# Three passes of two tiles' fills, taken in turns over two PSUM banks

## The edit

The three passes of the two tiles' fills alternate between the two banks: low by high for tile 0, then for tile 1, high by low for both, high by high for both. The waits for the scaled banks go with the first pass of each tile. The number of matmuls, their operands and the counts of the semaphores stay.

```diff
-            def fill(G, par, j, b, y):
-                high = maps_high[:, par, j * P:(j + 1) * P]
-                low = maps_low[:, par, j * P:(j + 1) * P]
+            def fill(G, par, duo, b, banks, scaled_first=None):
+
+
                 cols = slice(b * COLS, (b + 1) * COLS)
-                nc.tensor.matmul(y[:, :], low, filter1_high[:, cols], start=True, stop=False)
-                nc.tensor.matmul(y[:, :], high, filter1_low[:, cols], start=False, stop=False)
-                nc.tensor.matmul(y[:, :], high, filter1_high[:, cols], start=False,
-                                 stop=True).then_inc(inner_ready, 1)
+                at = [slice((duo * 2 + a) * P, (duo * 2 + a + 1) * P) for a in range(2)]
+                for a in range(2):
+                    if scaled_first is not None:
+                        pe.wait_ge(fill_scaled, scaled_first + a)
+                    elif not positive(G) and a:
+                        pe.wait_ge(maps_low_ready, 1)
+                    nc.tensor.matmul(banks[a][:, :], maps_low[:, par, at[a]], filter1_high[:, cols], start=True, stop=False)
+                for a in range(2):
+                    nc.tensor.matmul(banks[a][:, :], maps_high[:, par, at[a]], filter1_low[:, cols], start=False, stop=False)
+                for a in range(2):
+                    nc.tensor.matmul(banks[a][:, :], maps_high[:, par, at[a]], filter1_high[:, cols], start=False,
+                                     stop=True).then_inc(inner_ready, 1)
 
             def group(G, par, more1, more2):
                 pe.wait_ge(maps_low_ready if positive(G) else first_low_ready, G + 1)
                 for step in range(STEPS):
                     duo, i = step // S_FILLS, step % S_FILLS
-                    for a in range(2):
-                        if positive(G * STEPS + step):
-                            pe.wait_ge(fill_scaled, G * (TILES * S_FILLS) + (step * 2 + a - 1))
-                        if not positive(G * STEPS + step) and a:
-                            pe.wait_ge(maps_low_ready, 1)
-                        fill(G, par, duo * 2 + a, i, s_banks[a])
+                    if positive(G * STEPS + step):
+                        fill(G, par, duo, i, s_banks, G * (TILES * S_FILLS) + (step * 2 - 1))
+                    else:
+                        fill(G, par, duo, i, s_banks)
                     if positive(G * STEPS + (step - 1)):
                         pe.wait_ge(chain_added, (G * STEPS + (step - 1)) * (2 * UNIT_H))
-                    for a in range(2):
-                        fill(G, par, duo * 2 + a, S_FILLS + i, v_banks[step % 2 * 2 + a])
+                    fill(G, par, duo, S_FILLS + i, v_banks[step % 2 * 2:step % 2 * 2 + 2])
```

## The program it belongs to

```python
def _cin_forward(inputs, filters):
    x0 = inputs
    prev = inputs
    outs = []
    for W in filters:
        z = jnp.einsum('bhd,bmd->bhmd', x0, prev)
        b, h, m, d = z.shape
        z = z.reshape(b, h * m, d)
        cur = jnp.einsum('bpd,pn->bnd', z, W[0])
        cur = jax.nn.relu(cur)
        prev = cur
        outs.append(cur)
    result = jnp.concatenate(outs, axis=1)
    return jnp.sum(result, axis=-1)
...
z = _L0_rec_ref(e, L0_rec_filter_0, L0_rec_filter_1)   # e: 1024 x 32 fields x 32
h = jnp.concatenate([z, dense_ctx], axis=1)
h = jnp.maximum(h @ W_top1 + b_top1, 0.0)
h = jnp.maximum(h @ W_top2 + b_top2, 0.0)
y = h @ W_top3
```

## Baseline

| | before |
|---|---|
| median of 3 runs | 1720.88 us (1719.58 to 1720.91) |
| profiled execution, its own time | 1721.33 us |
| its span | 1719.6 us |
| PE busy | 1678.3 us (98%) |
| DVE busy | 1539.1 us (90%) |
| ACT busy | 1413.8 us (82%) |
| POOL busy | 1414.7 us (82%) |
| chain that ended last | PE 95%, POOL 3%, issue 1% |

### Its profile

One profiled execution on the slowest core, in us unless ns is written; L12 is line 12 of the kernel. 1 busy time (PEld: TensorE's weight loads), 2 busy tenths in 40 slices (PEclk: granted clock), 3 DMA queues, 4 the chain that ended last, 5 costly groups with the idle time before them and its releaser, 6 DMA issues.

```text
span 1719.6 us, 35333 instructions
## 1 busy us (share of the span) xinstructions
PE 1678.3 (98%) x7163; PEld 1334.2 (78%) x7163; DVE 1539.1 (90%) x4457; ACT 1413.8 (82%) x4710; POOL 1414.7 (82%) x1174
## 2 busy tenths in 40 slices
PE   2999999999999999999999999999999999999998
PEld 1788888888888888888888888888888888888883
DVE  3899999999999999999999999999999999999982
ACT  2788888888888888888888888888888888888882
POOL 7688888988998898898898888889889867656664
PEclk9999999999999999999999999999999999999999
DMA  4565666566566566566566656656656656565540
GB/s 103 129 149 130 143 147 139 135 146 150 127 147 157 121 150 156 124 147 148 132 141 146 143 134 143 150 127 149 160 119 149 153 128 141 143 136 133 143 87 0
DMA packets 121831, 232.36 MB, mean 135 GB/s; under 512 B 17784, under 2 KB 39608, under 8 KB 121801
## 3 DMA queue, kind: packets, MB, share of 16 engines
q0 software_dynamic: 42736, 120.74, 38.7%
q1 hardware_dynamic: 78242, 110.57, 19.9%
q10 hardware_dynamic: 823, 0.75, 0.1%
HBM read 107.22 MB, written 8.26 MB: 67 GB/s over the span
## 4 chain that ended last, share of the span: by engine, by line
PE 95%; POOL 3%; issue 1%; DVE 0%; ACT 0%; DMA 0%; POOLq 0%; DVEq 0%
PE inner L911 27%; PE inner L913 27%; PE inner L912 27%; PE maps_sum L854 3%; PE maps_sum L851 3%; PE maps_sum L850 3%; POOL embedded L384 1%; PE maps_sum L832 1%; POOL scaled L411 1%; PE inner L983 1%; PE inner L892 1%; PE maps_sum L821 0%; POOL scaled L400 0%; POOL total L425 0%; POOL total L417 0%
## 5 line engine op out<-in xcount | busy, mean ns | idle before, releaser
L596 ACT ACTIVATE scaled<-inner,fields 128x128 f32<-128x128 f32 x4096 | 1115.0, 385 | 232.7 <-PE inner L913 207.2
L767 DVE SCALAR_TENSOR_TENSOR scaled<-inner,fields,scaled 128x128 f32<-128x128 f32 x4096 | 1103.8, 341 | 117.7 <-PE inner L913 87.1
L911 PE MATMUL inner<-filter_high,maps_low 128*128 128x512 f32 x2048 | 814.3, 398 | 1.0 <-DVE maps_low L740 1.0
L913 PE MATMUL inner<-filter_high,maps_high 128*128 128x512 f32 x2048 | 808.6, 395 | 0.0
L912 PE MATMUL inner<-filter_low,maps_high 128*128 128x512 f32 x2048 | 807.5, 394 | 0.0
L411 POOL TENSOR_TENSOR scaled<-scaled 128x1024 f32<-128x1024 f32 (+1 forms) x256 | 508.2, 1985 | 55.3 <-DVE rests L734 45.2
L911 PEld LDWEIGHTS inner<-filter_high,maps_low 128*128 128x128 f32 x2048 | 385.6, 188 | 100.5 <-issue 9.4
L913 PEld LDWEIGHTS inner<-filter_high,maps_high 128*128 128x128 f32 x2048 | 385.3, 188 | 90.6
L912 PEld LDWEIGHTS inner<-filter_low,maps_high 128*128 128x128 f32 x2048 | 386.3, 189 | 85.9
L384 POOL DMA_INDIRECT embedded<-in_tbl,ids_all x256 | 371.7, 1452 | 72.7 <-issue 67.9
L392 POOL DMA_DIRECT2D scaled<-scaled x127 | 166.4, 1310 | 127.5 <-ACT scaled L596 124.2
(11 more groups left out here) (88 smaller groups left out, 663.0 us busy)
## 6 DMA issues: line engine op xcount, KB each, us to landing
scaled<-scaled POOLq DMA_DIRECT2D x127, 896.0 KB, 7.5
pairs<-wrapped_fields SPq DMA_DIRECT2D x313, 256.0 KB, 8.3
repeated<-wrapped_fields SPq DMA_DIRECT2D x63, 256.0 KB
wrapped_fields<-early_t SPq DMA_DIRECT2D x126, 64.0 KB
embedded<-in_tbl,ids_all POOLq DMA_INDIRECT x256
top<-in_W_top SPq DMA_DIRECT2D x2, 256.0 KB
top<-in_W_top SPq DMA_DIRECT2D x1, 512.0 KB
pairs<-wrapped_fields ACTq DMA_DIRECT2D x2, 256.0 KB, 4.7
```

The source lines that it names most:

```text
L596: last = nc.scalar.activation(scaled[:, duo, a, at:at + MAPS], s_banks[a][:, c * MAPS:(c + 1) * MAPS], ACT.Copy, scale=fields[:, par, j, i ...
L767: nc.vector.scalar_tensor_tensor(out=acc, in0=v_banks[step % 2 * 2 + a][:, c * MAPS:(c + 1) * MAPS], scalar=fields[:, par, duo * 2 + a, h: ...
L911: nc.tensor.matmul(y[:, :], low, filter1_high[:, cols], start=True, stop=False)
L913: nc.tensor.matmul(y[:, :], high, filter1_high[:, cols], start=False, stop=True).then_inc(inner_ready, 1)
```

## Measured

New time over old: 1.1349, so slower.

The kernel with the change takes 1952.76 us (median of 4 runs, 1952.62 to 1953.01), where the kernel before takes 1720.24 us beside it: 1.1349 times as long, 95% interval 1.1334 to 1.1364. The loss is 232.5 us.

A forecast was written before the change was run, and what follows sets the result against it. TensorE, busy 98%, was taken to bound the kernel; losses of 4 x 0.64 + 0.54 + 0.41 = 3.5 us a group, about 224 us over 64 groups, gave 1945 us, range 1895 to 1985.

The forecast's parts named there:

- TensorE bounds the kernel before, and taking turns costs or gains nothing in itself: TensorE, busy 98% of the span, starts passes every 0.23 us with or without a bank change; alternation itself changes nothing.
- the rival that was named: Alternating banks shortens passes to about 0.21 us and ScalarE's handover is quicker: about 1600 us; faster by over 0.2%: 0.03.
- A slack of 0.4 us becomes a wait, and the loop closes: Second scaled bank: released 0.4 us before TensorE wants it; the change makes that a wait of about 0.5 us.
- the restart: From ScalarE's release of the second scaled bank until TensorE runs again: estimated 0.12 us, called an unsure term.
- The size of the loop: Handovers of ScalarE's two banks: 0.70, 0.43, 2.18 and 0.12, so 3.43 us a step against TensorE's 2.79.
- Which steps lose: Of a group's eight steps, four lose 0.64 us, one 0.54, one 0.41, two nothing: 3.5 us a group.
- One cover: Extra TensorE passes behind a step that hide the loop: eight (1.86 us) and four (0.93 us) cover it fully.
- VectorE keeps its slack: VectorE's banks are doubled by step and keep a whole step of slack.
- ScalarE's time is a term of the loop: ScalarE's 2.18 us for both scaled banks counts in the 3.43 us loop, though it idles 0.62 us a clean step.

## Review

### Why the prediction was right

The main cause: the change moves the two handovers of ScalarE's banks toward each other and past each other. The first bank is handed to ScalarE two passes later (at the fifth of six passes, not the third), and the second is wanted back two passes earlier (before the second pass, not the fourth). That closes a loop through both engines, of 3.46 us a step, where TensorE's own twelve passes take 2.79. With the old order of passes and only the wait and the count moved to those places, the kernel took 1953.75 us, the time of the change (1952.76), against 1720.91 before. Below, the wait is where TensorE stops until ScalarE has scaled a bank, and the count is the semaphore step that lets ScalarE start on one.

- **TensorE bounds the kernel before, and taking turns costs or gains nothing in itself.** Right. Passes start 0.23 us apart in both kernels. With only VectorE's fills taking turns the kernel took 1722.25 us, ratio 1.0007 (0.9997 to 1.0016). This also puts an end to the rival that was named, passes shortened to 0.21 us by a change of bank and a quicker handover to ScalarE (about 1600 us): two passes that alternate between the banks take 0.47 us from start to start, as two passes in one bank did before, and ScalarE still starts 0.44 us behind the start of the first bank's last pass.
- **A slack of 0.4 us becomes a wait, and the loop closes.** Right. Moving the wait alone cost 56 us (1777.37 us) and moving the count alone cost 59 us (1779.5 us), not half of 232 each. The slack absorbs more than half of a single move: the old order's loop is 3.46 - 0.93 = 2.53 us, 0.26 under TensorE's own 2.79, and a single move adds 0.47. (The 0.4 us runs from ScalarE's end to the pass; the restart, 0.05, and a longer first pass behind a wait, 0.10, come off it.)
- **The size of the loop.** It was put at 3.43 us: 0.70 for three passes, 0.43 from the start of the first bank's last pass to ScalarE's start, 2.18 for ScalarE, and 0.12 for the restart. It measured 3.46, and two terms were off in opposite ways: the step from ScalarE's end to TensorE's next start, an estimate that rested on no row, is 0.05 us and not 0.12, but the first pass behind a wait takes 0.33 us and not 0.23, which makes the three passes 0.80. That the two misses nearly cancel is luck. Here the Trainium skill, "TensorE: Matmul & The Clock Gate", Step-by-step, bears on it: it says that weight loads are pulled ahead so that the next weights load while the current matmul runs. The trace agrees for passes that follow each other (0.19 us loads that start with the matmul before), and behind a wait the load stands at 811.22, where its matmul is drawn at 811.23, instead of under the matmul before:

```profile
811.22 0.19 PEld L917 LDWEIGHTS inner<-filter_high,maps_low 128*128 128x128 f32 x1 [0.84 <-ACT scaled L596]
```

That this load is what makes the first pass 0.10 us longer is the likely reading; no run changed the load alone.
- **Which steps lose.** Of eight steps in a group, four were to lose 0.64 us, one 0.54, one 0.41, and two nothing, 3.5 us in all. In the trace of the changed kernel, five steps in a row, from one pass behind a wait (807.76) to another (825.06), take 17.30 us where TensorE's own time is 5 x 2.79 and 0.1 for the transpose; they lose 3.25 us (3.10 was said). The three steps from there to 836.85, 11.79 us for 49 passes of 0.232 us, lose 0.42 (0.41 was said). That is 3.67 us a group. The mis-sized term is the loop's length, 3.43 said and 3.46 measured: 0.03 us in five steps of each of 64 groups is about 10 us, which covers the 8 us by which 1945 fell short of 1952.76. One cover was thinner than said. Behind step 4 ScalarE also rounds pairs for the next group, so its scaling starts 1.49 us behind the start of the first bank's last pass (825.86) and not 0.44:

```profile
827.35 2.22 ACT L596 ACTIVATE scaled<-inner,fields 128x128 f32<-128x128 f32 x8
```

It ends at 829.57, and behind the eight passes the pass that needs it starts at 829.79: the cover holds by about 0.2 us.
- **VectorE keeps its slack.** Right: in the kernel after, neither TensorE's matmuls nor its weight loads wait for VectorE's adding, and with VectorE's fills alone in turns no loss could be measured.
- **ScalarE's time is a term of the loop, though ScalarE was idle 18% of the time before.** With two instructions a bank in place of four (1.57 us in place of 2.17 for both banks; half of the fields are left out) the changed kernel took 1736.68 us: shortening an engine that is 72% busy gave back 216 us.

### What to carry to other kernels

A bank or buffer that two engines hand to and fro has a loop of its own: from the moment one side is let in to the moment it hands over, plus the other side's whole turn, plus both latencies. As long as that sum is under the bound engine's own period it costs nothing, and beyond it every step pays the difference; so when the order of work inside a step is changed, look at how many instructions stand between the wait and the count, not at how many there are in all. Interleaving two accumulations delays the first result and asks for the second buffer earlier. It is free where the loop still stays under the period: with buffers to spare, as VectorE's four banks here, or nearly so with a shorter turn on the other side, as with ScalarE's 1.57 us.

### What the runs showed that was not expected

- **A short wait on TensorE can be missing from its busy row.** With the wait alone moved, 56 us were lost, yet TensorE is still 98% busy by the page and its chain share is 95%, as before:

```profile
PE 1736.6 (98%) x7163; PEld 1311.9 (74%) x7163; DVE 1548.8 (87%) x4457; ACT 1413.1 (80%) x4710; POOL 1401.9 (79%) x1174
...
PE 95%; POOL 3%; issue 1%; DVE 0%; ACT 0%; DMA 0%; POOLq 0%; DVEq 0%
```

The busy time grew from 1678.3 to 1736.6 us with the same 7163 matmuls. A matmul is drawn 0.39 us long while the next may start after 0.23, so a start that comes 0.11 us late shows no gap. The weight loads' list of waits does show it: 92.7 us, 265 waits for ScalarE, where the list of before has none.

- **A wait costs TensorE more than the wait.** The pass behind a wait takes 0.33 to 0.34 us from start to start in place of 0.23, be the wait long (0.40 us idle) or short. So 0.10 us comes on top each time. With the wait alone moved, the pass in front takes 0.34 us too, but that is the wait itself: 3.00 - 2.79 - 0.10 = 0.11. And a bank that comes free just ahead of the pass's turn is still late, because the weight load is due one pass earlier. With ScalarE's shorter turn, ScalarE ended at 807.89 (806.32 + 1.57), ahead of the pass's own turn at 807.98, but the load, due at 807.75 with the matmul before it, was held until 807.94:

```profile
807.75 0.69 PE L917 MATMUL inner<-filter_high,maps_low 128*128 128x512 f32 x2
808.28 0.62 PE L919 MATMUL inner<-filter_low,maps_high 128*128 128x512 f32 x2
...
807.94 0.19 PEld L917 LDWEIGHTS inner<-filter_high,maps_low 128*128 128x128 f32 x1 [0.23 <-ACT scaled L596]
```

The two passes took 0.53 us in place of 0.47, which is the 0.06 that each such step lost.
- **What a scale taken from memory costs ScalarE is shown in part.** In the changed kernel a 256-column copy without such a scale was followed after 0.31 us by the next instruction:

```profile
814.48 0.43 ACT L549 ACTIVATE spread<-repeated 128x256 f32<-128x256 f32 x1
814.79 0.35 ACT L529 ACTIVATE early<-embedded 128x128 f32 x1
```

Four scaling instructions of that width took 1.57 us together, and one is 0.478 us by its group's mean, so they start (1.57 - 0.478) / 3 = 0.36 us apart. The two differ in more than the scale: the copy reads SBUF and writes PSUM, the scaling reads PSUM and writes SBUF. So the 0.05 us between them isn't shown to be the scale's. Closer to each other are instructions of 512 columns that all go from PSUM to SBUF, here in the run with ScalarE's shorter turn (the second number behind the bar is the mean ns of one):

```profile
L654 ACT ACTIVATE embedded<-inner,bias 128x512 f32<-128x512 f32 x4 | 2.7, 687 | 14.3 <-PE inner L988 14.3
...
L502 ACT ACTIVATE dense_in<-inner,bias 128x512 f32<-128x512 f32 x2 | 1.4, 687 | 2.1 <-PE inner L892 2.1
...
L576 ACT ACTIVATE embedded<-maps_sum 128x512 f32<-128x512 f32 x1 | 0.6, 612 | 0.0
L576 ACT ACTIVATE embedded<-spread 128x512 f32<-128x512 f32 x1 | 0.6, 597 | 3.5 <-PE spread L866 3.5
```

With a bias taken from memory one takes 687 ns, and two plain copies take 612 and 597 ns, 75 to 90 ns less. The Trainium skill, "ScalarE: Activation LUTs", What ACT_TABLE_LOAD costs, states that an instruction takes longer for each operand that is a pointer to one value a partition, by about 93 ns. These durations agree with it roughly; they are of few instructions, and no run changed the operand alone.
